# Aggregation of a graph kernel: all edges by gathered rows, or part of the nodes by a matrix that is built on the chip

### What does this kernel compute?

```python
# layernorm(v) = (v - mean) / sqrt(var + 1e-5), over the features
msgs = layernorm(x)[src] * edge_weight[:, None]
agg  = segment_sum(msgs, dst, num_segments=3125)          # dst is sorted
x    = x + agg @ W.T + b
n    = layernorm(x)
shared = mlp3(n)                                          # 256 -> 256 -> 128 -> 256, relu
all_out = four experts' mlp3(n)                           # 256 -> 128 -> 64 -> 256, relu
gates = softmax(n @ gW + gb); the two largest are kept and softmaxed again
x = x + shared + weighted sum of the two experts
```

### What was edited?

Nodes 0 to 2431 (19 tiles of 128) are still summed from gathered rows: 308 chunks in 26 batches of 12, of which two (24 chunks) come from the raw input. The chunk's matrix is 128x32, relative to the first edge of its group of three chunks; it is now the stationary operand and the rows are the moving one, so a product writes 32 output partitions by 256 features. Four groups of three chunks write the four quarters of one PSUM bank. ScalarE copies the bank, and a second product with a 0/1 matrix puts the four 32-node pieces in their place in the sum of a unit of nodes ("merge").

Nodes 2432 to 3124 take no gather. For every five of them the 128 edges from the first one on are loaded as plain records (source, destination, weight; 144 loads of 1.5 KB from a begin that is counted on the chip). VectorE makes one-hot matrices of the source's low 7 bits, its high bits and the node, TensorE multiplies them into a dense matrix (sources by nodes, 25 x 128 rows), and this is multiplied with the normalised rows that are still in SBUF. ScalarE's queue now issues the table stores, each right behind its group; the checks that choose the path come behind the table's work. The loops are unrolled, and the order of the steps on TensorE, ScalarE and VectorE is laid down when the kernel is built, by a list schedule with a fixed cost for each step. An expert's second layer writes a 64-partition half instead of 128 with zero columns. The sizes, and the code on each engine:

```diff
-BATCH = 8
-MARGIN = 44
-WINDOW = STEP + 2 * MARGIN
+MARGIN = 28
+G_TILES = 19
+G_NODES = G_TILES * P
+G_CHUNKS = -(-(G_NODES + MARGIN) // STEP)
+SLOT = 32
+TRIPLE = 3
+BATCH = 12
+QUADS = 3
+N_BATCHES = -(-G_CHUNKS // BATCH)
+BASES = 4 * N_BATCHES
+BELOW = MARGIN
+REACH = STEP * (BATCH - 1) + 2 * MARGIN + STEP
+RAW_BATCHES = 2
+RING = 3
+KEEP = 6
+ROW_SLOTS = RING * BATCH
+WIN = 5
+HI = N_TILES
...
 # the list schedule picks, on TensorE, the first ready of: batch, steps of open units, pieces of the dense path
+    pieces = []
+    for v in range(len(DENSE)):
+        pieces += [("build", k) for k, (w, g) in enumerate(GROUPS) if w == v]
+        pieces += [("mult", v, h) for h in range(HI)]
...
@@ SyncE: records
+            def load_records(i):
+                v, t0, n = BLOCKS[i]
+                if t0 == 0:
+                    sp.wait_ge(s_begin_i, v + 1)
+                with sp.Fori(0, n, GROUP) as t:
+                    _, begins = nc.values_load_multi_w_load_instructions(
+                        begin_i[0:1, v, bass.ds(t + t0, GROUP)], engines=[sp.engine], min_val=0,
+                        max_val=N_EDGES - P, skip_runtime_bounds_check_because=
+                        "VectorE takes the minimum with the last begin, and counts are not negative")
+                    for k, at in enumerate(begins):
+                        sp.dma_start(records[:, bass.ds(t + (REC0[v] + t0 + k), 1), :].rearrange(
+                            "p t c -> p (t c)"), rec[bass.ds(at, P), :]).then_inc(s_records[i], 16)
...
@@ GpSimd: gathers
+                for b in range(RAW_BATCHES, N_BATCHES):
+                    for i in range(QUADS):
+                        slot = b % RING * QUADS + i
+                        if b >= RING:
+                            pool.wait_ge(s_used[slot], b // RING)
+                        for pos, j in quad(b, i):
+                            c = b * BATCH + j
+                            pool.indirect_dma_start(
+                                rows[:, b % RING * BATCH + pos, :], None, table[:, :],
+                                bass.IndirectOffsetOnAxis(ap=src_all[:, c:c + 1], axis=0)
+                            ).then_inc(s_rows[slot], 16)
...
@@ TensorE
 # before: two products of 96 columns for a chunk
-                    last = pe.matmul(agg_ps[parity][:, k, first_node + skip:first_node + WINDOW],
-                                     rows[:, j, k * P:(k + 1) * P], select[:, j, skip:],
-                                     start=False, stop=False, skip_group_check=True)
+            def select_batch(b):
+                pe.wait_ge(s_select, b + 1)
+                if b:
+                    pe.wait_ge(s_windows, b)
+                if b < RAW_BATCHES:
+                    pe.wait_ge(s_row_normed, b + 1)
+                    pe.wait_ge(s_row_normed_v, b + 1)
+                for i in range(QUADS):
+                    pe.wait_ge(s_rows[b % RING * QUADS + i], rows_wait(b, i))
+                for i in range(QUADS):
+                    for pos, j in quad(b, i):
+                        g = j // TRIPLE
+                        final = b * BATCH + j + 1 == G_CHUNKS or i == TRIPLE - 1
+                        last = pe.matmul(window_ps[SLOT * g:SLOT * (g + 1), 0:D],
+                                         select[:, b % RING, j, :],
+                                         rows[:, b % RING * BATCH + pos, :], start=(i == 0), stop=final)
+                    last.then_inc(s_used[b % RING * QUADS + i], 1)
+            def merge(n):
+                unit = UNITS[n]
+                mine = batches_of(unit)
+                pe.wait_ge(s_windows, mine[-1] + 1)
+                pe.wait_ge(s_place, mine[-1] + 1)
+                if n:
+                    pe.wait_ge(s["x1"], n)
+                lo_node = unit.tile * P
+                for b in mine:
+                    full = P if batch_size(b) == BATCH else SLOT * len(quad(b, 0))
+                    at = STEP * BATCH * b - BELOW
+                    lo, hi = max(lo_node, at), min(lo_node + unit.tok, at + REACH)
+                    for k in range(KD):
+                        last = pe.matmul(
+                            gathered_ps[:, k * PAIR + lo - lo_node:k * PAIR + hi - lo_node],
+                            windows[0:full, b % KEEP, k * P:(k + 1) * P],
+                            place[0:full, b % KEEP, lo - at:hi - at],
+                            start=(b == mine[0] and k == 0), stop=(b == mine[-1] and k == KD - 1),
+                            skip_group_check=True)
+                last.then_inc(s_merged, 1)
+            def build_group(k):
+                v, g = GROUPS[k]
+                pe.wait_ge(s_onehot, k + 1)
+                if k:
+                    pe.wait_ge(s_build_copied, k)
+                width = HI * WIN
+                for j in range(min(GROUP, WINDOWS[v] - g * GROUP)):
+                    last = pe.matmul(build_ps[:, j * width:(j + 1) * width], low_1h[:, k % RING, j, :],
+                                     high_node[:, k % RING, j, :, :].rearrange("p h n -> p (h n)"),
+                                     start=True, stop=True)
+                last.then_inc(s_built, 1)
+            def multiply(v, h):
+                if h == 0:
+                    pe.wait_ge(s_build_copied, sum(w <= v for w, _ in GROUPS))
+                    if v:
+                        pe.wait_ge(s_copied["D"], v)
+                tok = DENSE[v].tok
+                for k in range(KD):
+                    last = pe.matmul(dense_ps[:, k * PAIR:k * PAIR + tok],
+                                     xn_all[:, h, k * P:(k + 1) * P], dense[:, h, 0:tok],
+                                     start=(h == 0 and k == 0), stop=(h == HI - 1 and k == KD - 1),
+                                     skip_group_check=True)
+                if h == HI - 1:
+                    last.then_inc(s_multiplied, 1)
...
@@ VectorE
-                    dve.tensor_scalar(select[:, j, :], iota[:, 0:WINDOW],
-                                      rel_now[:, parity, j:j + 1], w_now[:, parity, j:j + 1],
-                                      ALU.is_equal, ALU.mult)
+            rulers()
+            dense_edge_floats()
+            statistics(0)
+            count_smaller(0)
+            statistics(1)
+            reciprocals(0)
+            begin_windows(0)
+            for g in range(2, len(groups)):
+                statistics(g)
+                reciprocals(g - 1)
+            edge_floats()
+            reciprocals(len(groups) - 1)
+            edge_places()
+            row_statistics(0)
+            choose_path()
+            row_shifts(0)
+            for b in range(1, RAW_BATCHES):
+                row_statistics(b)
+                row_shifts(b)
+            for v in range(1, len(DENSE)):
+                count_smaller(v)
+            for v in range(1, len(DENSE)):
+                begin_windows(v)
+            def selectors(b):
+                if b >= RING:
+                    for i in range(QUADS):
+                        dve.wait_ge(s_used[b % RING * QUADS + i], b // RING)
+                n = batch_size(b)
+                if b == 0:
+                    dve.wait_ge(s_wgt, 16 * 2)
+                c = slice(b * BATCH, b * BATCH + n)
+                chosen = select[:, b % RING, 0:n, :]
+                shape = [P, n, SLOT]
+                dve.tensor_tensor(chosen, slots[:, :].unsqueeze(1).to_broadcast(shape),
+                                  rel[:, :, :].rearrange("p w t -> p (w t)")[:, c].unsqueeze(
+                                      2).to_broadcast(shape), ALU.is_equal).then_inc(s_match, 1)
+                dve.wait_ge(s_match, b + 1)
+                dve.tensor_tensor(chosen, chosen, w_all[:, c].unsqueeze(2).to_broadcast(shape),
+                                  ALU.mult).then_inc(s_select, 1)
+            def placement(b):
+                if b >= KEEP:
+                    dve.wait_ge(s_merged, 1 + max(unit.i for unit in users_of(b - KEEP)))
+                if b == 0:
+                    dve.wait_ge(s_posn, 1)
...
+            def onehots(k):
+                v, g = GROUPS[k]
+                n = min(GROUP, WINDOWS[v] - g * GROUP)
+                c = slice(REC0[v] + g * GROUP, REC0[v] + g * GROUP + n)
...
+                node, high, low = node_1h[:, r, 0:n, :], high_1h[:, r, 0:n, :], low_1h[:, r, 0:n, :]
+                dve.tensor_tensor(node, iota[:, 0:WIN].unsqueeze(1).to_broadcast([P, n, WIN]),
+                                  wn_f[:, c].unsqueeze(2).to_broadcast([P, n, WIN]),
+                                  ALU.is_equal).then_inc(s_node_hit, 1)
+                dve.tensor_tensor(high, iota[:, 0:HI].unsqueeze(1).to_broadcast([P, n, HI]),
+                                  hi_f[:, c].unsqueeze(2).to_broadcast([P, n, HI]), ALU.is_equal)
+                dve.wait_ge(s_node_hit, k + 1)
+                dve.tensor_tensor(node, node, records[:, c, 2].bitcast(F32).unsqueeze(2).to_broadcast(
```

(179 more changed lines are left out.)

1436 lines of the change are left out of this document (802 added, 634 removed).

### Where does the old version spend its time?

How to read it: one execution, slowest core, us unless ns; L and a number is a source line. 1 busy time by engine, 2 the same in 40 slices (tenths; PEclk the granted TensorE clock), 3 DMA queues, 4 the chain that set the end, 5 groups by cost and what they waited for, 6 DMA issues and landing times.

```text
span 530.4 us, 7448 instructions
## 1 busy us (share of the span) xinstructions
PE 451.3 (85%) x2586; PEld 386.1 (73%) x2586; DVE 240.3 (45%) x992; ACT 123.4 (23%) x253; POOL 374.8 (71%) x401
## 2 busy tenths in 40 slices
PE   0057799999899899999899899999799899889785
PEld 0057788887787687787788778778688788778673
DVE  5979754455244154154152353363163163262251
ACT  2434222130130130130121121130131131132050
POOL 7777777777777777777777777777777777777200
PEclk9999799999799799699779879899799699799798
DMA  7978333434334334334333433433433433433200
GB/s 247 335 232 246 103 107 102 128 103 126 101 108 124 103 108 121 107 105 122 108 101 101 125 107 101 122 105 105 123 109 101 127 104 105 128 103 107 61 2 24
DMA packets 32116, 63.65 MB, mean 120 GB/s; under 512 B 8536, under 2 KB 19324, under 8 KB 32092
## 3 DMA queue, kind: packets, MB, share of 16 engines
q0 software_dynamic: 18768, 51.27, 33.4%
q1 hardware_dynamic: 13036, 12.07, 7.2%
q10 hardware_dynamic: 288, 0.00, 0.0%
HBM read 56.92 MB, written 6.40 MB: 119 GB/s over the span
## 4 chain that ended last, share of the span: by engine, by line
POOL 63%; issue 21%; DVE 6%; PE 5%; DMA 2%; ACT 1%; POOLq 1%; SPq 0%; DVEq 0%
POOL rows L368 63%; DVE stats L774 1%; DMA x_sb<-in_x 1%; DVE row_stats L824 1%; PE agg_ps L534 1%; DVE select L763 1%; PE agg_ps L588 1%; PE agg_ps L555 1%; DMA rows<-normalised_rows,src_now 1%; ACT h L466 0%; ACT xn_all L422 0%; DVE rows L837 0%; DVE xn_all L791 0%; DVE mv L778 0%; PE agg_ps L626 0%
## 5 line engine op out<-in xcount | busy, mean ns | idle before, releaser
L368 POOL DMA_INDIRECT rows<-normalised_rows,src_now x359 | 342.3, 953 | 109.4 <-issue 108.8
L534 PE MATMUL agg_ps<-select,rows 128*128 128x96 f32 (+1 forms) x1564 | 232.8, 299 | 34.2 <-DMA rows<-normalised_rows,src_now 21.9
L534 PEld LDWEIGHTS agg_ps<-select,rows 128*128 128x128 f32 x1564 | 215.9, 211 | 61.6 <-DMA rows<-normalised_rows,src_now 32.1
L763 DVE TENSOR_SCALAR select<-iota,rel_now,w_now 128x96 f32<-128x96 f32 x392 | 100.0, 351 | 0.1
L588 PE MATMUL hid_ps<-xt,ew_sb 128*128 128x256 f32 (+1 forms) x192 | 44.7, 376 | 0.0
L433 ACT ACTIVATE sums<-agg_ps 128x696 f32<-128x696 f32 (+1 forms) x13 | 9.6, 740 | 140.9 <-PE agg_ps L534 140.9
L876 DVE TENSOR_TENSOR x<-tok_ps,x_sb 128x512 f32<-128x512 f32 (+1 forms) x12 | 8.0, 670 | 71.6 <-PE tok_ps L555 70.2
L466 ACT ACTIVATE h<-hid_ps,b_sb 128x256 f32<-128x256 f32 (+1 forms) x72 | 29.5, 462 | 44.6 <-PE hid_ps L588 44.6
L354 POOL DMA_INDIRECT rows<-in_x,src_now x32 | 30.5, 953 | 9.6 <-issue 9.3
L588 PEld LDWEIGHTS hid_ps<-xt,ew_sb 128*128 128x128 f32 x192 | 34.0, 192 | 3.8 <-issue 0.3
L555 PE MATMUL tok_ps<-gnn_wt_sb,sums 128*128 128x256 f32 x92 | 36.6, 568 | 0.0
(11 more groups left out here) (127 smaller groups left out, 384.5 us busy)
## 6 DMA issues: line engine op xcount, KB each, us to landing
rows<-normalised_rows,src_now POOLq DMA_INDIRECT x359, 2.8
x_sb<-in_x SPq DMA_DIRECT2D x6, 512.0 KB, 9.4
normalised_rows<-xn_all SPq DMA_DIRECT2D x6, 512.0 KB
out<-y SPq DMA_DIRECT2D x11, 256.0 KB
rows<-in_x,src_now POOLq DMA_INDIRECT x32, 5.8
ew_sb<-in_ew SPq DMA_DIRECT2D x1, 512.0 KB
gnn_wt_sb<-in_gnn_wt SPq DMA_DIRECT2D x1, 256.0 KB
sw_sb<-in_sw SPq DMA_DIRECT2D x1, 256.0 KB
```

What stands on the lines that cost most here:

```text
L368: pool.indirect_dma_start(rows[:, j, :], None, table[:, :], bass.IndirectOffsetOnAxis(ap=src_now[:, parity, j:j + 1], axis=0)).then_inc(s_ ...
L534: last = pe.matmul(agg_ps[parity][:, k, first_node + skip:first_node + WINDOW], rows[:, j, k * P:(k + 1) * P], select[:, j, skip:], start= ...
L763: last = dve.tensor_scalar(select[:, j, :], iota[:, 0:WINDOW], rel_now[:, parity, j:j + 1], w_now[:, parity, j:j + 1], ALU.is_equal, ALU.mult)
```

### What were the times without the change?

| | before |
|---|---|
| median of 3 runs | 531.22 us (530.85 to 531.37) |
| span of the profiled execution | 530.4 us |
| TensorE busy | 451.3 us, 85% |
| GpSimd busy | 374.8 us, 71% |
| VectorE busy | 240.3 us, 45% |
| ScalarE busy | 123.4 us, 23% |
| DMA | 63.65 MB, 120 GB/s on average |
| instructions | 7448 |

### What did the forecast say?

GpSimd's gathers were taken as the bound, with TensorE (about 357 us) as tight: gathers from about 40 us, 5 for the ring and 358 for 284 gathers give 403; tail 30 makes 433, order 5 makes 438 us, between 422 and 462.

### Faster or slower?

The kernel now needs 12.9% less time.

The changed kernel takes 462.45 us (median of 4, 460.05 to 466.25) against 531.04 us, a ratio of 0.871 [0.866, 0.876]: 69 us less, and 24 more than forecast. The profiled execution has a span of 459.3 us.

A forecast was written before the change was run, and what follows sets the result against it.

The forecast's parts named there:

- TensorE stays in budget because products into four column quarters overlap: picking 36 us, TensorE 357 in all: On TensorE: 308 picking products overlapped four ways take 36 us, against 144 one after another; all its work sums to about 357.
- Table gathers start at 40 us, picking at 55: At the start: raw gathers run until 33 us, table and flag hold the next until about 40, picking starts near 55.
- A ring of three batches costs GpSimd 5 us: On GpSimd: with picking starting near 55 us and a ring of three batches, GpSimd loses about 5 us.
- 284 gathers at 1.26 us: On GpSimd: 284 gathers at 1.26 us each take 358 us more, which gives 403 us.
- A tail of 30 us behind the last gather for one unit alone: After the last gather: one unit alone should need about 30 us, where the kernel before had a tail of 36.
- 5 us for a fixed order in which TensorE falls behind: On TensorE: 5 us added for a fixed order in which TensorE, busy over 90%, falls behind.
- The rival, that TensorE becomes slow enough to lose: On TensorE: quarters do not overlap, picking takes 144 us, TensorE needs 465 us, end near 540 us; slower given 0.02.

### Why the prediction missed

The kernel got 69 us faster where 93 were forecast; 462.45 us lies just outside the range. Below, picking is TensorE's work of summing a batch's gathered rows, a dense unit is a group of up to 256 nodes summed by the dense matrix, and the tail is what follows the last gather. **The gain** has two halves: GpSimd issues 83 gathers fewer, the last one 81 us earlier; and picking costs TensorE 41 us instead of 233, in 308 products of which four into different column quarters overlap, which leaves room for the 105 us of building the dense matrix and multiplying by it (451 us of TensorE became 364). **The main cause of the measured time** is that the changed kernel is no longer paced by the gathers but by the fixed order of TensorE's steps: with 90 of its 284 table gathers left out it still took 460.2 us, and with only the order laid anew, from the start, gather interval and step costs that the trace shows, it took 450.7. The order cost 11.8 us where the forecast allowed 5; two mis-sized terms, the gathers' interval and the tail, make up most of the rest of the 24 us.

- *TensorE stays in budget because products into four column quarters overlap: picking 36 us, TensorE 357 in all.* Right. Measured 40.8 and 364 us. With the three products of each quarter issued one after another the picks took 74.7 us and the kernel 495.4. The Trainium skill, "TensorE: Matmul & The Clock Gate", section on packing small matmuls, gives 2.38 times for three column tiles; here twelve products, 0.45 us each at full width, take 1.43 us up to the next step's start (132.21 to 133.64 us), 3.8 times faster for four quarters, so the trace agrees and goes one tile further.
- *Table gathers start at 40 us, picking at 55.* Right: 40.7 and 55.3.
- *A ring of three batches costs GpSimd 5 us.* It cost nothing; GpSimd waited for no buffer.
- *284 gathers at 1.26 us.* Mis-sized: 1.31 us, 372.7 us from first to last. VectorE's new operations with two inputs lengthen gathers that they meet (1.92 us at worst, 0.95 alone); without its large one-hot operations the mean busy time fell from 1009 to 970 ns, and the last gather came 10.8 us sooner. In the kernel before, 392 comparisons with one tensor input (351 ns each) left it at 953 ns. The traces point to the second input in SBUF: in the kernel before, five of the seven table gathers over 1.05 us met the addition of the graph layer's bias, both of whose inputs are in SBUF (up to 1.51 us), while gathers that met mainly an addition with one input in PSUM took 0.95 us in both kernels. It was not tried by itself. The Trainium skill, "SBUF — State Buffer", section "Who interferes with whom", says that such an instruction contends with a GpSimd instruction that reads SBUF, and infers that building descriptors is not hit; here the gathers, which build descriptors and read their row numbers from SBUF, were slowed, so the trace agrees with the first and, for such gathers, not with the inference. Less the ring's 5 us, GpSimd's stream ends at 413 us instead of 403.
- *A tail of 30 us behind the last gather for one unit alone.* Mis-sized: with the order laid anew, where the last batch was picked 2 us after its last gather, it took 36 us (411.05 to 447.4), as in the kernel before. The forecast left out that a lone unit fills no wait: there, from 413 us on, TensorE was busy 23.3 of 34.4 us, between waits for VectorE and ScalarE and at a granted clock of 0.90.
- *5 us for a fixed order in which TensorE falls behind.* This is the step that failed in kind. It was taken as a small surcharge on GpSimd's sum, because TensorE's work (357 us) seemed to fit beside the gathers. But the work was not what counted: without 39 us of it the kernel took 460.6 us. The order was planned with 14.1 us of TensorE for a unit of 256 nodes, and the costs taken from the trace add up to 16.3; planned so, the last dense unit came ahead of the last three gathered ones. Their chains then ran one by one, each 33 us from graph-layer product to graph-layer product (363.6, 396.4, 430.0), with picks up to 22 us behind their gathers and no dense work left to fill the waits (it ended at 336 us). TensorE was busy 78% there. With the planned start and gather interval corrected but the step costs left, the order kept that shape and the time stayed at 463.3 us. The order cost 11.8 us where 5 were allowed. Which of the order's differences brings this was not separated: the corrected step costs alone, with the old start, were not run.

Counted against the reordered kernel, in which the gathers set the pace again and end at 411 us instead of 403, the three misses are 8 + 6 + 7 = 21 of the 24 us between forecast and measurement; the other 3 lie between that kernel's profiled span (447.4 us) and its median time (450.7), which the forecast did not tell apart.

The rival, that TensorE becomes slow enough to lose, did not happen; the half of it that did is that TensorE took over as the pace-maker, by its order and not by its work.

### What carries over to other kernels?

When a change brings a second engine close to the first one's load, sum each engine's own path to the end, chains and waits included, and not the first one's with a surcharge. A static order is only as good as the step costs it was planned with: plan again from the trace once the kernel runs, keep filling work for the last chains, and do not let short steps queue behind a chain of waits, as the picks did here by up to 22 us. A pace test is cheap: leave out a third of the suspected engine's work and see whether the time moves (here leaving out 90 of 284 gathers brought 2 us).

### What did the hardware show that was not expected?

- Less work went with a lower clock: with 59 us of products left out, the mean granted clock, a mean of stretches at 2.4 and 1.2 GHz, fell from 0.963 to 0.922 (0.82 between 300 and 350 us, where TensorE was busy 37 of 50 us), and TensorE's busy time fell by 39 us only.
- Three products to one quarter, then three to the next, still overlapped in part: 2.9 us a batch against 1.43 with the quarters alternating and 5.4 for twelve products of 0.45. With the quarters alternating, four passes started within 25 ns, and the next four 216 to 240 ns after the first; with the quarters in turn a batch's first passes, all into one quarter, started one by one, 0.22 to 0.28 us apart.
- A gather that met a row of VectorE operations with two inputs in SBUF took up to 1.92 us instead of 0.95.
